# Turning the attention's bias columns behind the scores of a step's fourth quarter

## The diff under test

The turning of `cb3` moves from the end of the third quarter to the fourth, behind the scores of that quarter's tile. ScalarE's eviction of it moves from the third quarter, where it stood between the normalisation and the Exp, to the head of the fourth; so the third quarter's Exp, the router's Exp and the eighth mixing pass come before it. In the fourth quarter it comes before the eviction of the turned probabilities.

```diff
@@ ScalarE, body2, for t in range(T)
+                    if t == 3 and runs(S1):
+                        need(act, b_cbtr, g1 + 1)
+                        need(act, b_cbm, g1)
+                        nc.scalar.activation(cbt[:, :], bank[2][0:CB, 0:P // 2].bitcast(BF16), ACT.Copy).then_inc(b_cbt, 1)
                     s, tt = (S2, t - 2) if t > 1 else (S3, t + 2)
                     if runs(s):
...
                     if t == 2 and runs(0):
                         norm(u, par % 2, (2, 3))
-                    if t == 2 and runs(S1):
-                        need(act, b_cbtr, g1 + 1)
-                        need(act, b_cbm, g1)
-                        nc.scalar.activation(cbt[:, :], bank[2][0:CB, 0:P // 2].bitcast(BF16), ACT.Copy).then_inc(b_cbt, 1)
                     if runs(S2):
@@ TensorE, body2, behind the scores
                         ins.then_inc(b_sc, 1)
+                    if t == 3 and runs(S1):
+                        need(pe, b_cbs, 4 * g1 + 4)
+                        need(pe, b_vv, g1 + 1)
+                        nc.tensor.transpose(bank[2][0:CB, 0:P // 2].bitcast(BF16), cb3[:, :, :, :].rearrange("p a t h -> p (a t h)"),
+                                            ident_bf[:, :]).then_inc(b_cbtr, 1)
...
-                    if t == 2 and runs(S1):
-                        need(pe, b_cbs, 4 * g1 + 4)
-                        need(pe, b_vv, g1 + 1)
-                        nc.tensor.transpose(bank[2][0:CB, 0:P // 2].bitcast(BF16), cb3[:, :, :, :].rearrange("p a t h -> p (a t h)"),
-                                            ident_bf[:, :]).then_inc(b_cbtr, 1)
```

## The program it belongs to

```python
q = x @ Wq.T
k = x @ Wk.T
v = (x @ Wv.T).reshape(b, l, h, dh).transpose(0, 2, 1, 3)
scores = jnp.einsum('bld,hd,bsd->bhls', q, mixing, k)
cb = jnp.einsum('bsd,hd->bhs', x, Wb)
scores = (scores + cb[:, :, None, :]) / scale
probs = jax.nn.softmax(scores, axis=-1)
ctx = jnp.einsum('bhls,bhsd->bhld', probs, v)
return ctx.transpose(0, 2, 1, 3).reshape(b, l, d) @ Wd.T + bd
```

## Where the time went without the edit

| | us |
|---|---|
| median of 3 runs | 539.06 |
| lowest and highest | 538.6 and 542.53 |
| profiled execution, its own time | 542.88 |
| profiled execution, span | 541.1 |
| TensorE busy (share of the span) | 484.9 (90%) |
| VectorE busy | 389.7 (72%) |
| ScalarE busy | 367.8 (68%) |
| GpSimd busy | 366.2 (68%) |

### Its profile

The page is one execution under the profiler, slowest core; times in us unless marked ns, Lnnn a source line. Parts: engine busy times, 40 slices in busy tenths (PEclk is TensorE's granted clock), DMA queues, the critical chain, the costliest instruction groups (busy, mean ns, idle before and its releaser), DMA issues.

```text
span 541.1 us, 15541 instructions
## 1 busy us (share of the span) xinstructions
PE 484.9 (90%) x4183; PEld 376.9 (70%) x4184; DVE 389.7 (72%) x1384; ACT 367.8 (68%) x793; POOL 366.2 (68%) x606
## 2 busy tenths in 40 slices
PE   2679999997999999999998999977889999999991
PEld 2679999982456665555555555544788999999991
DVE  6967888923778999988878988899747455555550
ACT  1669999987888878777777777753465455445440
POOL 6847888843545578888887888865767765565662
PEclk9989999997999999999999999999599999999997
DMA  9536665900000000000000000002555322222210
GB/s 316 164 110 181 172 176 172 296 4 2 1 1 2 2 17 21 18 16 17 22 22 16 15 11 20 21 22 64 161 160 163 90 75 68 67 65 68 70 56 7
DMA packets 32636, 39.91 MB, mean 74 GB/s; under 512 B 5296, under 2 KB 19250, under 8 KB 32578
## 3 DMA queue, kind: packets, MB, share of 16 engines
q1 hardware_dynamic: 27648, 30.43, 19.7%
q0 software_dynamic: 4256, 8.53, 4.7%
q10 hardware_dynamic: 674, 0.27, 0.2%
HBM read 29.88 MB, written 9.66 MB: 73 GB/s over the span
## 4 chain that ended last, share of the span: by engine, by line
PE 57%; POOL 14%; DVE 11%; issue 11%; ACT 2%; DMA 1%; POOLq 1%; SPq 0%; DVEq 0%; ACTq 0%
PE bank L799 11%; PE bank L811 11%; PE bank L843 6%; PE bank L724 6%; PE bank L737 3%; POOL rs L416 3%; PE bank L904 3%; POOL rows L436 3%; PE bank L873 3%; DVE mx L1266 2%; PE bank L917 2%; PE bank L826 2%; PE bank L862 2%; PE bank L787 2%; DVE xs L1237 2%
## 5 line engine op out<-in xcount | busy, mean ns | idle before, releaser
L536 POOL DMA_INDIRECT out<-eo_b,er_b x53 | 57.7, 1088 | 40.8 <-DVE eo_b L1208 22.7
L436 POOL DMA_INDIRECT rows<-row,pos x64 | 65.2, 1019 | 20.8 <-issue 18.1
L811 PE MATMUL bank<-w_sb,xs 128*128 x552 | 73.5, 276 | 0.9 <-DVE xn_area L1208 0.9
L843 PE MATMUL bank<-xs,qt 128*64 128x512 f32 x256 | 69.9, 625 | 1.8 <-DVE pr L1269 1.6
L724 PE MATMUL bank<-tok_area 128*128 128x128 f32 x512 | 70.2, 281 | 0.0
L811 PEld LDWEIGHTS bank<-w_sb,xs 128*128 128x128 f32 x552 | 67.5, 193 | 1.4 <-issue 1.2
L724 PEld LDWEIGHTS bank<-tok_area 128*128 128x128 f32 x512 | 65.2, 196 | 1.5
L625 ACT ACTIVATE xs<-bank 128x512 f32<-128x512 f32 x69 | 41.2, 597 | 36.7 <-PE bank L799 36.7
L1013 DVE BATCH_NORM_STATS2 st<-xs 128x6 f32<-128x128 f32 x256 | 55.0, 277 | 14.3 <-POOL nm L418 9.8
L1266 DVE TENSOR_REDUCE mx<-bank 128x8 f32<-128x512 f32 x64 | 44.0, 687 | 28.1 <-PE bank L848 24.2
L654 ACT ACTIVATE pe_<-pr 128x512 f32<-128x512 f32 x64 | 40.0, 626 | 29.9 <-DVE pr L1269 29.6
(11 more groups left out here) (193 smaller groups left out, 1073.7 us busy)
## 6 DMA issues: line engine op xcount, KB each, us to landing
xs<-in_x SPq DMA_DIRECT2D x64, 256.0 KB, 2.8
tok_out<-in_w SPq DMA_DIRECT2D x16, 256.0 KB, 2.9
er_b<-rows SPq DMA_DIRECT2D x53, 66.0 KB, 1.9
w_sb<-in_w SPq DMA_DIRECT2D x12, 256.0 KB, 5.4
tok_area<-rows SPq DMA_DIRECT2D x16, 66.0 KB, 2.5
rows<-row,pos POOLq DMA_INDIRECT x64, 2.4
out<-eo_b,er_b POOLq DMA_INDIRECT x53, 2.5
rows<-pad SPq DMA_DIRECT2D x12, 66.0 KB
```

The lines of the kernel that those rows point to most:

```text
L436: nc.gpsimd.indirect_dma_start(out=rows[:, :], out_offset=bass.IndirectOffsetOnAxis(ap=pos[:, k, t:t + 1], axis=0), in_=row[:, k, t, 0:ROW ...
L536: nc.gpsimd.indirect_dma_start(out=out, out_offset=bass.IndirectOffsetOnAxis(ap=r[:, TOKEN:TOKEN + 1].bitcast(I32), axis=0), in_=o, in_off ...
L811: ins = mm(dst[:, 0:D], hidt[:, on.k(3), c, :], w2_sb[:, bass.ds(e2, 1), c, :], start=(c == 0), stop=(c == HC - 1))
L843: mm(sc[s * SEQ:(s + 1) * SEQ, :], qt[:, k, c:c + SEQ], kmix[:, k, :, c:c + SEQ], start=True, stop=False, skip_group_check=True)
```

## On the chip

Run time went up by 0.63%.

The changed kernel took 543.33 us, median of 7 runs (541.63 to 545.62), beside 539.35 us for the kernel before (7 runs, 538.60 to 542.53). The ratio is 1.0063, with a 95% interval of 1.0032 to 1.0093: slower, by about 3.4 to 4.0 us. Ratios in this document are taken over executions in the chip's faster state, medians over all.

What follows compares the result with a forecast made beforehand. GpSimd was taken to pace the late steps. Early and sixth-group losses summed to +4 us; against them stood the 0.4 us slide and a guessed overlap gain, net +2.5 us: 541.5 us, range 535.5 to 545.5.

Steps and rivals of the forecast that it cites:

- the likeliest case: Whole kernel: time within 1% of the kernel before, chance 0.60; faster by over 1% 0.18, slower by over 1% 0.22.
- GpSimd sets the pace; the 1.1 us a step does not come off.: Late attention steps: GpSimd's 16.25 us step sets the pace, so TensorE's 9.7 us of waits at the turning are no gain.
- TensorE slides forward 0.4 us once and then waits for `cbm`.: Late steps: freed at the turning, TensorE moves ahead 0.4 us once, then waits at bias product L848 for `cbm`.
- 0.3 us in each of four early steps, 1.5 us for the first two.: Early steps: later eviction delays `cbm` and L848, costing 1.3 us over four steps plus 1.5 us for the first two.
- At the sixth group GpSimd loses 1.4 us just as it becomes the limit.: Sixth group's step: GpSimd itself loses 1.4 us as it becomes the limit, a cost in the sum.
- A changed overlap of VectorE and GpSimd gives 0.1 to 0.2 us a step.: Nine steps: a guessed gain of 0.1 to 0.2 us each from VectorE and GpSimd overlapping differently.
- The slide comes back at the end, 0.4 us.: End of the attention: TensorE's one-time slide forward was counted as a gain of 0.4 us.
- The named way to the other side: Late steps: slide undoes VectorE's overlap with GpSimd's bias chain, most of 9.7 us comes off, 532 us; over 1% faster 0.18.

## Review

### Why the prediction was right, and where it was not

The changed kernel took 543.33 us beside 539.35 us (ratio 1.0063, interval 1.0032 to 1.0093). The prediction was 541.5 us with a range of 535.5 to 545.5 and the likeliest case within 1%. Direction and range hold. Two terms of the sum were wrong, and that the total came within 2 us is partly luck. Over the attention the early steps cost 1.7 us less than their term, the step at the onset 0.2 us less, and the end gave 0.6 us more back, while the late steps came out 3.6 us worse.

**The main cause.** ScalarE's eviction of the turned bias columns was put behind the Exp, the router's Exp and a mixing pass, so GpSimd got them later. With TensorE's half of the change alone (turning behind the scores, eviction left in the third quarter) the kernel took 540.21 us, 0.9993 of the kernel before (0.9967 to 1.0019). With the late eviction added it is the changed kernel, at 1.0063. In the traces the two differ by 3.84 us over the attention: 1.70 in the first six steps, 1.16 in the next two, 0.86 in the late ones and 0.12 behind them. The moved turning is not free of cost either: alone it made the late steps 1.35 us longer in all, and 0.57 us came back in the early steps and 1.09 us behind the last group. So 2.21 us of the changed kernel's loss stand in the late steps, 1.13 in the first six and 1.20 in the next two, and 0.97 us came back at the end.

**"GpSimd sets the pace; the 1.1 us a step does not come off."** Right. TensorE's waits for GpSimd's third bias part were 9.7 us before and 10.1 us after. With GpSimd's 1.23 us addition cut short in the kernel before, most late steps fell from 16.26 to between 15.1 and 15.2 us, and the kernel took 534.09 instead of 539.87 us. The wait that looked like the gain was TensorE's slack against GpSimd. In a late step of the kernel before, GpSimd was busy for 13.2 of 16.26 us, and the rest were pauses of at most 0.57 us between its orders.

**"TensorE slides forward 0.4 us once and then waits for `cbm`."** Right: the changed kernel has a new idle time of 0.36 us ahead of the bias product in the late steps.

**"0.3 us in each of four early steps, 1.5 us for the first two."** The place was right, the size was not. The first two gave 1.05 us, in one wait at the second group. The next four gave 0.08 us together: `cbm` came 1.14 us later against TensorE (the estimate was 1.35), and ended just before its reader was free anyway (159.42 and 159.47 us in the third group). An estimate of 0.3 us that rests on a margin of the same size can come out as nothing.

**"At the sixth group GpSimd loses 1.4 us just as it becomes the limit."** Right. It lost 1.27 us there, and TensorE's next two steps took 1.20 us longer.

**"A changed overlap of VectorE and GpSimd gives 0.1 to 0.2 us a step."** This is the step that failed, in sign; it was a guess without a row behind it. The slide of TensorE put VectorE's mixing passes over other orders of GpSimd, and the late steps became longer: 16.47 to 16.61 us instead of 16.26 us for most, 2.21 us over seven steps. Under a pass, one order went from 0.19 to 0.41 us, another from 0.22 to 0.33. Before, passes lay over other orders, but the longest of those (0.41 instead of 0.23 us) stood ahead of a pause that was 0.33 us instead of 0.57, and so cost nothing. With VectorE's passes cut to 8 of 512 columns in both kernels all of these orders were short again, and the late steps were 16.1 us in the kernel before and 16.2 us in the changed one. The Trainium skill, page "SBUF — State Buffer", section "Who interferes with whom", says that a VectorE instruction in a two-port mode, which a `tensor_scalar` can enter, and a GpSimd instruction block each other fully: the first to issue has the shared ports for its whole length. The trace agrees with it: the order that took 0.41 us ended at 326.46, 0.05 us behind the pass that covered it (325.93 to 326.41 us).

**"The slide comes back at the end, 0.4 us."** The part behind the last group became 0.97 us shorter. That part varied between 21.8 and 24.9 us over the traces of eight kernels, and what sets it stays open.

**The named way to the other side** was that the slide would undo the overlap and most of the 9.7 us would come off. The overlap was real, but even with the passes cut short the kernel before kept steps of 16.1 us: GpSimd's own orders, with the pauses between them, fill these.

### What to carry to other kernels

- A wait of the busiest engine for a small result of another one is only a gain if that other engine has time to spare. Lay its orders, with the pauses between them, end to end over one step; if they fill it, moving the waiting order changes who waits where, and nothing else.
- An order that feeds the pacing engine belongs as early as its input allows. Behind 1.2 us of other work the small eviction cost nearly nothing where its reader had slack (0.08 us over four steps), and its full delay where the slack had just run out (1.20 us).
- A shift of a few tenths between two engines can lengthen the orders of a third that contends with one of them. Its sign can't be guessed; it has to be read from which orders fall together, and whether a pause behind a longer order takes up its extra time.

### What the runs showed of the hardware

- GpSimd's small orders took 0.19 to 0.25 us alone and 0.28 to 0.51 us under VectorE's mixing passes of 0.42 to 0.48 us (float32, from SBUF to SBUF, 512 columns). With passes of 8 columns they took 0.19 to 0.27 us.
- With the late eviction alone, the granted clock fell to 0.50 to 0.66 of full behind waits of TensorE of 1.87 and 2.10 us, with 27 us at full clock between. Behind a third wait, of 2.10 us, it stayed at 1.00. With GpSimd's addition cut short in the kernel before it fell to 0.50 behind a wait of 2.22 us. Waits of 1.1 us in each late step did not do that in the kernels before and after the change, at 1.00 from 200 to 365 us. The times of the kernel with the late eviction alone spread over 11 us.
- At one step of the loop VectorE stood 2.8 to 3.1 us with no releaser in the profile, in all eight kernels. That step was 0.6 to 0.7 us longer than its neighbours in the kernels before and after the change. With GpSimd's addition cut short it was 2.6 us longer in the changed kernel, and 3.6 us in the kernel before, where the granted clock fell too. What the stall is stays open.
